# Decoder layer on eight cores: regrouped queues, angles and query scale, and the second self-attention tile's max scores moved

### What is the reference?

```python
# self-attention: 16 heads of 16, causal, ALiBi
scores = einsum("bhqd,bhkd->bhqk", q, k) / sqrt(16)
scores = where(causal, -inf, scores) + alibi_bias
x = layernorm(x + softmax(scores) @ v @ Wo.T + bo)
# cross-attention: 32 heads of 8 over ctx (64 x 128 a sequence), q and k turned by axial RoPE of pos
q, k = rope(x @ Wq, pos), rope((ctx @ Wkv)[k half], pos)
x = layernorm(x + softmax(q k / sqrt(8)) @ v @ Wout + bout)
# feed-forward, hidden 1024
x = layernorm(x + (silu(x @ wg.T) * (x @ wu.T)) @ wd.T)
```

### What was edited?

ScalarE no longer scales wq, nor GpSimd bq; the factor goes into the head columns that `spread_q` multiplies with. The angle inputs have a buffer and a transfer of their own, issued by ScalarE; the angles are the first work of VectorE, both Sin activations come ahead of the splits, and the table goes out and in on GpSimd's queue. Two small activations load the Sin and the Exp table. The orders of the loads on SyncE's queue, of ScalarE's, GpSimd's and VectorE's lists change as shown. On TensorE and VectorE all of `max_scores(S, 1)` and `maxima(S, 1)` come ahead of `scores(S, 0, 0)` and of the rotation. The diff, with the moved helpers `store_angles` and `load_angles` left out where they only change from `sp` to `pool`:

```diff
--- before.py
+++ after.py
@@ -42,8 +42,8 @@
 HPJ = 2
 JOBS = HID // P // HPJ
 ANGLES = NT * TOK * 8 // P
-PACK = {"bqk": 2 * EC, "rope_cols": 2, "s_heads": 2, "x_heads": 4, "pos": ANGLES, "mask_q": SEQ, "mask_k": SEQ,
-        "ident": P}
+PACK = {"bqk": 2 * EC, "s_heads": 2, "x_heads": 4, "mask_q": SEQ, "mask_k": SEQ, "ident": P}
+ROPE = {"rope_cols": 2, "pos": ANGLES}
 
 
 def waits_alone(eng):
@@ -211,10 +211,14 @@
 
 
     pack = sb("small_inputs", [P, sum(PACK.values())], F32)
-    part, at = {}, 0
-    for n, width in PACK.items():
-        part[n] = pack[:, at:at + width]
-        at += width
+    rope_pack = sb("rope_inputs", [P, sum(ROPE.values())], F32)
+    part = {}
+    for buf, widths in ((pack, PACK), (rope_pack, ROPE)):
+        at = 0
+        for n, width in widths.items():
+            part[n] = buf[:, at:at + width]
+            at += width
+    first_act = sb("first_act", [P, 2], F32)
     bqk = part["bqk"].rearrange("p (o c) -> p o c", o=2)
     ident, rope_cols, pos = part["ident"], part["rope_cols"], part["pos"]
     head_rows = {S: part["s_heads"][0:S.SPLIT], C: part["x_heads"][0:C.SPLIT]}
@@ -262,9 +266,9 @@
     s_cs = sem("cos_sin_loaded")
     s_set = sem("minus_half_set")
     s_vset = sem("value_buffers_set")
-    s_bq = sem("bq_scaled")
+    s_rope = sem("rope_inputs_loaded")
     s_mask = sem("masks_cast")
-    s_wq_scaled = sem("s_wq_scaled")
+    s_first = sem("first_activations")
     s_chi, s_clo = sem("ctx_high"), sem("ctx_low")
     s_angle = sem("angle_step")
     s_sines = sem("cos_sin_made")
@@ -336,6 +340,11 @@
 
     block = ctx.enter_context(nc.Block())
 
+
+    def shift_row(eng, L, t):
+        eng.wait_ge(L.mt, t + 1)
+        waits_alone(eng)
+        eng.dma_start(q3(L, t)[L.ROWS_M:L.ROWS_X], mT[t][0:L.MCOL]).then_inc(L.mrow[t], 16)
 
     @block.sync
     def _(sp):
@@ -362,11 +371,6 @@
                 sp.dma_start(to[0:2 * ROWS], both).then_inc(done, 16)
                 sp.dma_start(to[2 * ROWS:3 * ROWS], high).then_inc(done, 16)
 
-        def shift_row(L, t):
-            sp.wait_ge(L.mt, t + 1)
-            waits_alone(sp)
-            sp.dma_start(q3(L, t)[L.ROWS_M:L.ROWS_X], mT[t][0:L.MCOL]).then_inc(L.mrow[t], 16)
-
         def store(t):
             for pr in range(NP):
                 sp.wait_ge(F.new, NP * t + pr + 1)
@@ -375,19 +379,6 @@
 
         def load_late(i):
             sp.dma_start(late[i], a["late_w"][i]).then_inc(s_late[i], 16)
-
...
 
         def load_ffn(n):
             sp.dma_start(fw.raw[n], chunks(a[f"f_{n}"], EC)).then_inc(s_fw[n], 16)
@@ -406,41 +397,40 @@
             sp.dma_start(x_raw[t], chunks(a["x_T"][t], EC)).then_inc(s_x[t], 16)
 
         load_x(0)
-        for n in ("wq", "wk"):
-            sp.dma_start(s_raw[n], chunks(a[f"s_{n}"], EC)).then_inc(s_w[n], 16)
+        sp.dma_start(s_raw["wq"], chunks(a["s_wq"], EC)).then_inc(s_w["wq"], 16)
         sp.dma_start(pack[:], a["small"]).then_inc(s_pack, 16)
+        sp.dma_start(s_raw["wk"], chunks(a["s_wk"], EC)).then_inc(s_w["wk"], 16)
         load_x(1)
         sp.dma_start(s_raw["wv"], chunks(a["s_wv"], EC)).then_inc(s_w["wv"], 16)
+        sp.dma_start(biases[:], a["biases"]).then_inc(s_const, 16)
+        sp.dma_start(K3[C][:, :, 0:TOK], a["ctx_T"].rearrange("p (t n) -> p t n", t=NT)).then_inc(s_ctx, 16)
         load_late(0)
-        sp.dma_start(K3[C][:, :, 0:TOK], a["ctx_T"].rearrange("p (t n) -> p t n", t=NT)).then_inc(s_ctx, 16)
         move_rows(S, 0, 0)
         move_rows(S, 0, 1)
         load_rows(S, 0, 0)
+        move_rows(S, 1, 0)
         load_rows(S, 0, 1)
-        store_angles()
-        move_rows(S, 1, 0)
         move_rows(S, 1, 1)
-        load_angles()
         load_rows(S, 1, 0)
         load_rows(S, 1, 1)
-        shift_row(S, 0)
         sp.dma_start(stream[:].rearrange("p t r e -> p (t r) e"), chunks(a["x_tok"], NT * NP))\
             .then_inc(s_tok, 16)
+        sp.wait_ge(S.mt, 1)
+        waits_alone(sp)
         load_late(1)
+        shift_row(sp, S, 1)
         move_rows(C, 0, 1)
-        shift_row(S, 1)
         load_ffn("wg")
+        load_ffn("wu")
         load_rows(C, 0, 1)
         move_rows(C, 1, 1)
-        load_ffn("wu")
         load_rows(C, 1, 1)
         for i in range(2):
             load_ffn_down(i)
         for t in range(NT):
             move_rows(C, t, 0)
             load_rows(C, t, 0)
-        shift_row(C, 0)
-        shift_row(C, 1)
+        shift_row(sp, C, 1)
         store(0)
         store(1)
         sp.wait_ge(s_store, 16 * NT * NP)
@@ -448,6 +438,19 @@
 
     @block.gpsimd
     def _(pool):
...
         def zero_values(L, t):
             if L is C:
                 pool.wait_ge(S.pv, NP * (t + 1))
@@ -496,7 +499,6 @@
             nc.gpsimd.tensor_tensor(h_parts[j][1], hid[n % 2].rearrange("p (h n) -> p h n", h=HPJ),
                                     h_parts[j][0].bitcast(F32), ALU.subtract).then_inc(f_hlo, 1)
 
-        pool.dma_start(biases[:], a["biases"]).then_inc(s_const, 16)
         nc.gpsimd.memset(minus_half[:], -0.5).then_inc(s_set, 1)
         pool.wait_ge(s_set, 1)
         for t in range(NT):
@@ -504,8 +506,8 @@
         pool.dma_start(K3[S][S.SPLIT:S.ROWS_X].bitcast(F16), a["s_k_rows"].to_broadcast([7, NT, NG * TOK]))\
             .then_inc(S.const_rows, 16)
         pool.dma_start(q3(S, 0)[S.SPLIT:S.ROWS_M], a["q_rows"]).then_inc(S.const_rows, 16)
-        pool.wait_ge(s_pack, 16)
-        nc.gpsimd.tensor_scalar(bqk[:, 0], bqk[:, 0], S.d ** -0.5, None, ALU.mult).then_inc(s_bq, 1)
+        store_angles()
+        load_angles()
         for t in range(NT):
             ctx_input(t)
         cw.split_low(pool, nc.gpsimd, "wk")
@@ -523,15 +525,15 @@
         pool.wait_ge(s_const, 16)
         out_bias(S, 0)
         out_bias(S, 1)
+        fw.split_low(pool, nc.gpsimd, "wg", 0)
+        fw.split_low(pool, nc.gpsimd, "wg", 1)
+        zero_values(C, 0)
         inverse_deviation(S, 0, 0)
-        fw.split_low(pool, nc.gpsimd, "wg", 0)
         inverse_deviation(S, 0, 1)
-        zero_values(C, 0)
+        zero_values(C, 1)
         inverse_deviation(S, 1, 0)
-        fw.split_low(pool, nc.gpsimd, "wg", 1)
         by_cos(2)
         inverse_deviation(S, 1, 1)
-        zero_values(C, 1)
         by_cos(3)
         fw.split_low(pool, nc.gpsimd, "wd0")
         fw.split_low(pool, nc.gpsimd, "wd1")
@@ -641,35 +643,38 @@
             nc.scalar.activation(h_parts[j][0], hid[n % 2].rearrange("p (h n) -> p h n", h=HPJ),
                                  ACT.Copy).then_inc(f_hhi, 1)
 
-        act.wait_ge(s_w["wq"], 16)
-        nc.scalar.activation(s_raw["wq"], s_raw["wq"], ACT.Copy, scale=S.d ** -0.5).then_inc(s_wq_scaled, 1)
-        act.wait_ge(s_bq, 1)
-        high(0, 0)
-        high(0, 1)
-        cw.split_high(act, "wk")
-        high(1, 0)
-        high(1, 1)
+        act.dma_start(rope_pack[:], a["rope_small"]).then_inc(s_rope, 16)
+        act.wait_ge(s_set, 1)
+        nc.scalar.activation(first_act[:, 0:1], minus_half[:], ACT.Sin).then_inc(s_first, 1)
         act.wait_ge(s_angle, 9)
         nc.scalar.activation(angle[:, 3], angle[:, 0], ACT.Sin, scale=rope_cols[:, 1:2]).then_inc(s_sines, 1)
         nc.scalar.activation(angle[:, 2], angle[:, 2], ACT.Sin).then_inc(s_sines, 1)
-        plain(0)
+        nc.scalar.activation(first_act[:, 1:2], minus_half[:], ACT.Exp).then_inc(s_first, 1)
+        act.wait_ge(s_pack, 16)
+        high(0, 0)
+        high(0, 1)
+        high(1, 0)
+        high(1, 1)
+        cw.split_high(act, "wk")
         cw.split_high(act, "wv")
         sw.split_high(act, "wo")
+        plain(0)
+        shift_row(act, S, 0)
+        probs(S, 0, 0)
+        probs(S, 0, 1)
         plain(1)
         rot_high(0)
-        probs(S, 0, 0)
-        probs(S, 0, 1)
         probs(S, 0, 2)
         probs(S, 0, 3)
+        fw.split_high(act, "wg", 0)
         attn_high(S, 0, 0)
+        fw.split_high(act, "wg", 1)
         rot_high(1)
         probs(S, 1, 0)
         probs(S, 1, 1)
+        attn_high(S, 0, 1)
         for n in ("wq", "wo"):
             cw.split_high(act, n)
-        attn_high(S, 0, 1)
-        fw.split_high(act, "wg", 0)
-        fw.split_high(act, "wg", 1)
         probs(S, 1, 2)
         probs(S, 1, 3)
         attn_high(S, 1, 0)
@@ -687,6 +692,7 @@
         rot_high(3)
         fw.split_high(act, "wd0")
         fw.split_high(act, "wd1")
+        shift_row(act, C, 0)
         spread_q(C, 1)
         for k in range(C.STEPS):
             probs(C, 0, k)
@@ -875,7 +881,7 @@
         def angles():
 
             at, turns, cos, step = angle[:, 0], angle[:, 1], angle[:, 2], s_angle
-            dve.wait_ge(s_pack, 16)
+            dve.wait_ge(s_rope, 16)
             nc.vector.tensor_scalar(at, pos, rope_cols[:, 0:1], None, ALU.mult).then_inc(step, 1)
             dve.wait_ge(step, 1)
             nc.vector.tensor_scalar(turns, at, INV_TWO_PI, ROUND, ALU.mult, ALU.add).then_inc(step, 1)
@@ -891,36 +897,32 @@
             dve.wait_ge(step, 8)
```

(40 more changed lines are left out.)

### What does the profiler show before the change?

The page is one execution under the profiler, slowest core; times in us unless marked ns, Lnnn a source line. Parts: engine busy times, 40 slices in busy tenths (PEclk is TensorE's granted clock), DMA queues, the critical chain, the costliest instruction groups (busy, mean ns, idle before and its releaser), DMA issues.

```text
span 168.7 us, 3572 instructions; the slowest of 8 cores (166.0 to 168.7 us)
## 1 busy us (share of the span) xinstructions
PE 112.7 (67%) x1188; PEld 96.3 (57%) x1188; DVE 90.3 (54%) x191; ACT 54.4 (32%) x90; POOL 51.8 (31%) x61
## 2 busy tenths in 40 slices
PE   0399917009978793616254059698889999999950
PEld 0288905004656573515153048576779999999950
DVE  0016888248367766376399055625455554366352
ACT  0414330015225626411552072234551524122400
POOL 5602510069600386340308700001000445025302
PEclk9999995855599999675555556969999999999996
DMA  3883456684105948001302300000000000001001
GB/s 132 218 271 84 150 136 174 177 200 141 56 6 204 344 130 306 20 10 54 93 0 62 101 0 4 0 4 4 4 2 6 0 0 0 4 0 35 31 0 64
DMA packets 6786, 13.61 MB, mean 81 GB/s; under 512 B 1300, under 2 KB 4244, under 8 KB 6500
## 3 DMA queue, kind: packets, MB, share of 16 engines
q1 hardware_dynamic: 6544, 12.82, 25.5%
q0 software_dynamic: 224, 0.56, 1.4%
HBM read 10.67 MB, written 2.65 MB: 79 GB/s over the span
## 4 chain that ended last, share of the span: by engine, by line
PE 42%; DMA 23%; DVE 11%; issue 10%; ACT 4%; SPq 4%; POOL 3%; DVEq 1%; POOLq 0%; ACTq 0%
DMA cos_sin<-cos_sin_table 5%; PE pv L1146 5%; DMA q<-in_f_wg 4%; DMA x_split_parts<-q 4%; DMA q_rows<-x_split_parts 4%; PE chain L1031 4%; DMA s_split_parts<-k 3%; PE chain L1033 3%; PE chain L1032 3%; PE max_scores L1100 3%; DVE q L769 3%; PE max_scores L1031 2%; PE scores L1032 2%; PE max_scores L1033 2%; PE scores L1033 2%
## 5 line engine op out<-in xcount | busy, mean ns | idle before, releaser
L490 POOL TENSOR_TENSOR rstd<-rstd,minus_half 128x1 f32<-128x1 f32 x12 | 6.7, 558 | 57.8 <-DVE rstd L832 57.8
L602 ACT ACTIVATE probs<-scores 128x512 f32<-128x512 f32 x24 | 14.0, 595 | 16.9 <-PE scores L1128 16.6
L1146 PE MATMUL pv<-values,probs 128*64 128x64 f32 x384 | 17.7, 241 | 1.4 <-ACT probs L602 1.4
L1146 PEld LDWEIGHTS pv<-values,probs 128*64 128x64 f32 x384 | 15.3, 152 | 3.7 <-issue 3.1
L777 DVE TENSOR_REDUCE maxima<-max_scores 128x8 f32<-128x512 f32 x18 | 11.8, 686 | 6.8 <-PE max_scores L1100 6.8
L496 POOL TENSOR_TENSOR self_w_then_hidden<-s_k,self_w_then_hidden 128x512 fp32r<-128x512 f32 x7 | 9.0, 1290 | 13.1 <-ACT self_w_then_hidden L641 13.1
L473 POOL TENSOR_TENSOR rot<-rot,cos_sin 128x512 f32<-128x512 f32 x4 | 5.6, 1394 | 22.1 <-DMA cos_sin<-cos_sin_table 13.5
L769 DVE TENSOR_SCALAR q<-q_rows,small_inputs 96x2048 f16<-96x2048 f16 x10 | 7.2, 764 | 6.1 <-DMA q_rows<-x_split_parts 4.8
L1039 PE MATMUL chain<-q,probs 128*128 128x256 f32 x16 | 5.6, 515 | 7.1 <-ACT probs L645 7.1
L1128 PE MATMUL scores<-q,x_k 97*64 97x256 f16 x64 | 7.2, 313 | 4.5 <-DMA q<-maxima_t 4.5
L1100 PE MATMUL max_scores<-x_k,q 96*128 96x64 f16 x96 | 5.7, 224 | 6.6 <-DVE q L769 6.4
(11 more groups left out here) (168 smaller groups left out, 354.2 us busy)
## 6 DMA issues: line engine op xcount, KB each, us to landing
probs<-in_late_w SPq DMA_DIRECT2D x2, 512.0 KB, 9.0
q<-in_f_wg SPq DMA_DIRECT2D x1, 1024.0 KB, 7.4
q<-in_f_wu SPq DMA_DIRECT2D x1, 1024.0 KB, 10.4
probs<-in_f_wd SPq DMA_DIRECT2D x2, 512.0 KB, 5.0
q<-in_x_T SPq DMA_DIRECT2D x2, 256.0 KB, 5.6
s_split_parts<-q SPq DMA_DIRECT2D x4, 128.0 KB
s_split_parts<-k SPq DMA_DIRECT2D x4, 128.0 KB
q_rows<-s_split_parts SPq DMA_DIRECT2D x2, 256.0 KB, 4.1
```

What stands on the lines that cost most here:

```text
L602: nc.scalar.activation(PT[pr][:, bass.ts(x, 512)], psX[k % 2][:], ACT.Exp).then_inc(L.exp, 1)
L1146: last = nc.tensor.matmul(psO[pr][(h % 2) * SEQ:(h % 2 + 1) * SEQ, col:col + VW], PT[pr][:, bass.ts(h, SEQ)], vb(L, t)[:, pr, h * L.VS:h * ...
```

### How fast was the old version?

| | |
|---|---|
| time, median of 2 runs | 170.2 us (169.61 to 170.78) |
| the profiled execution's own time | 170.34 us |
| its span (slowest core) | 168.7 us; cores 166.0 to 168.7 |
| TensorE, VectorE, ScalarE, GpSimd busy | 112.7, 90.3, 54.4, 51.8 us |
| hardware DMA queue (SyncE's) | 12.82 MB |
| chain that ended last | TensorE 42%, DMA 23%, VectorE 11%, issue 10% |

### What was predicted before the run?

Up to 66 us a relay of small steps and transfers, not an engine's work, was taken as the bound; the early gain is nearly all lost to the gate weights' wait, so 170.2 - 1.8 = 168.4 us, range 165.0 to 171.5.

### Did it help?

Slower: a run takes 4.0% more time than it did.

The kernel became slower: 177.68 us (median of 11 runs) against 171.13 us for the kernel before (10 runs); the ratio is 1.040, 95% interval 1.037 to 1.044. The profiled execution took 177.9 us, its slowest core 176.3.

The account below looks back on a forecast made before the run.

Parts of the forecast that it names:

- the price of this collision: Before 66 us: waiting for the gate weights, with their splits ahead, loses nearly all won earlier; first rstd about 57 us.
- the sum stays at 170.2 less 1.8 us: Whole kernel: only the up weights' gain stays, 1.06 us and perhaps one more of slack, giving 168.4 us.
- The table load and the scaling of the query weights go away: Kernel start: the first projection no longer waits for ScalarE's table load and wq scaling; about 2 us won.
- The first scores at about 34 us: First tile's attention: early angles, shift row on ScalarE's queue and preloaded Exp table bring scores from 37.79 to about 34 us.
- The shift row on ScalarE's queue: Ahead of the first scores: the first tile's shift row, issued at 33.25 us behind other work, helps bring scores to about 34.
- already done: Ahead of the first scores: the second tile's max scores, some 4 us of TensorE, finished before those scores start at about 34.
- The gate weights issued at 42 us and landed at 49 to 50: End of the stage before 66 us: load behind the cross attention's moved keys, issued at 42 instead of 49.45, landing 49 to 50.
- ScalarE splits them ahead of the first `attn_high`, and GpSimd both halves ahead of the first rstd: Before the first rstd: about 1.06 us on ScalarE, 2.38 per GpSimd half plus zeroing; rstds about 57 and 61 to 62 us.
- The up weights no longer hold ScalarE ahead of `x_hi`: Near 63.85 us, just ahead of x_hi: up weights issued right behind the gate weights save 1.06 us, perhaps one more.
- The strongest way to slower: Late second tile's rows or moved keys delay all scores and the gate weights: 173 to 174 us; slower overall had chance 0.10.
- Behind 66 us all stays: Rest of the kernel after 66 us: no change expected in its time.

### Why was the prediction wrong?

The forecast was 168.4 us within 165.0 to 171.5, a small gain; measured were 177.68 us against 171.13, slower by 4.0% (3.7 to 4.4).

**The main cause** is that the split of the gate weights was moved ahead of the first tile's `attn_high` on ScalarE and ahead of the first rstd (the inverse deviation of the layer norm) on GpSimd, while the weights land only at 54.5 us. ScalarE idles 7.97 us for them; `attn_high`, whose input TensorE had finished at 49.2 us, runs at 55.51 instead of 49.63, and the second tile's `probs` start at 59.4 us instead of 51.8. With the splits put back to their places in both lists (and the zeroing of the value buffers with them), and everything else of the change kept, the kernel took 169.4 us (ratio to the kernel before 0.990, 0.980 to 1.000) against 177.7. Each list holds the stretch by itself: with ScalarE's alone put back the kernel took 179.3 us, as the first rstd then waits on GpSimd until 64.9 us; with GpSimd's alone 176.6 us (two runs). With the lists kept and the weights loaded early (issued at 32.9 us instead of 47.5) it took 173.1 us, so the late landing is most of the loss. The 2.3 us that then stay above the kernel before are not the place in the lists alone, as that load also makes the first scores 0.9 us later.

**The step that failed** is the price of this collision. The forecast said that the wait for the gate weights takes back nearly all that the start had won, so that the sum stays at 170.2 less 1.8 us; the wait took back all of it and 6.5 us more.

Point by point:

- *The table load and the scaling of the query weights go away, about 2 us at the start.* This came: TensorE starts at 4.89 us instead of 7.06. It was lost by 29 us: the first max scores (the products whose maximum is taken off the scores) start at 29.36 us, before at 25.51.
- *The first scores at about 34 us.* This came out wrong too: they start at 40.43. The first tile's max scores, which wait for its key rows, start 3.9 us later than before. With the cosine and sine table held back they started at 26.9 us instead of 28.3 (medians of the cores; 25.5 before), so its load beside the stores and loads of the rows is about half of the delay; the other half is open. The shift row on ScalarE's queue gained nothing either: issued at 34.84 us it took 5.5 us to land. And the second tile's max scores were put at some 4 us of work "already done", without their wait: their keys' load is issued at 31.88 us, no later than before (32.21), and they start at 36.83 and end at about 40.5. With them behind the first scores again, these still started only at 39.71.
- *The gate weights issued at 42 us and landed at 49 to 50.* Sized too early by the same error: issued at 47.47, landed near 54.5. The duration was about right (6.99 us against 7.36 in the kernel before).
- *ScalarE splits them ahead of the first `attn_high`, and GpSimd both halves ahead of the first rstd; nearly all that was won is lost.* The collision was seen but mis-sized, partly by the landing (54.5 us against 49 to 50). I followed only the rstd, to 57 us, and the second one, to 61 or 62; they came at 63.18 and 67.98. What I did not follow is ScalarE's list behind the wait: `attn_high`, the second half's split, `rot_high`, and then the second tile's four `probs`. Nor did I count two prices that come with it: VectorE's additions beside GpSimd's low halves (2.9 us more for two of them), and TensorE at a granted clock of 0.50 from 50 to 65 us, where it had 1.00 before (some 2 us, an estimate from the matmuls of both traces).
- *The up weights no longer hold ScalarE ahead of `x_hi`, the input of the cross attention.* True in the trace (their split at 69.13 waits for nothing), and worthless behind a stretch that ends 7.3 us later. With the splits put back `x_hi` starts 1.3 us earlier than in the kernel before (63.55 against 64.81), near the 1 us forecast; whether that is the up weights' doing was not tried apart.
- *The strongest way to slower: the second tile's rows or the moved keys come late, 173 to 174 us.* The first tile's rows came late, the second tile's did not, and the moved keys were stored at 45.71 us (40.38 before), which pushed the load of the gate weights. But with scores and keys as late and only the splits put back the kernel took 169.4 us, so this lateness by itself does not make the kernel slower than before. What it costs beside the gains of the rest of the change was not measured.
- *Behind 66 us all stays.* This held: from the start of `x_hi` to the end of the span it is 103.9 us before, 104.2 after, and 104.3 with the lists put back (167.8 less 63.55).

The order that gives the change its title, the second tile's max scores ahead of the first tile's scores, is not to blame. With it put back to the old order the kernel took 180.5 us, 2.8 us more than with the change: the gate weights' load, behind the second tile's shift row in the same queue, goes out 2.9 us later, and ScalarE waits 10.35 us instead of 7.97. That was measured with the splits at their new places; whether it gains anything with the splits at their old ones was not tried.

### What carries over to other kernels?

Where engines work through fixed lists, an item that waits for a transfer belongs behind everything whose inputs are ready before that transfer lands: read the landing time first, then the place, and follow the whole list behind the item, on every engine that has a share in it. If a move is tied to two lists (here a high half on one engine and a low half on another), undo both before you judge: ScalarE's alone gave nothing back, GpSimd's about 1 us at most, both together 8 us. And before you count a gain at the start of a relay of small steps, name the wait that ends last in the stage; here it was the load of the gate weights, and the 2.2 us won at the start were gone by 29 us.

### What did the runs show of the hardware?

A VectorE operation with both inputs in SBUF took several times as long while GpSimd worked. VectorE's timeline of the kernel after, while GpSimd's `f_wg_lo` ran from 55.74 to 60.9 us:

```profile
56.32 2.37 DVE L749 TENSOR_TENSOR rot<-rot 128x512 f32<-128x512 f32 x1
...
59.57 1.91 DVE L754 TENSOR_TENSOR k<-rot,k 128x512 f16<-128x512 f32 x1 [0.19 <-ACT k L583]
```

With ScalarE's splits alone put back, GpSimd is idle when VectorE comes to them, and the first of the two takes 0.68 us (at 50.42), the second 0.69. The first takes 2.36 to 2.38 us on all eight cores of the kernel after, and 0.68 on all eight with the splits put back. Together the two took 2.9 us longer (2.37 + 1.91 less 0.68 and 0.69), in a stretch in which the first is on the chain of waits and VectorE's next step follows right behind the second. The Trainium skill's page "SBUF — State Buffer", section "SBUF: two separate sides", says that VectorE and GpSimd share one pair of ports under an exclusive lock, which a VectorE operation with two inputs in SBUF needs only against a GpSimd operation that reads SBUF, and that the loser is held for the whole instruction of the other. The trace agrees: 2.37 against 0.68 us.

A transfer of 8 KB took 1.8 to 7.1 us from issue to landing. The second tile's shift row, alone in the queues at 42 us, took 1.8 us (kernel after); the first tile's, issued beside loads of 512 KB, took 4.4 us on SyncE's queue in the kernel before, 5.5 us on ScalarE's queue in the kernel after, and 7.1 where the load of the cosine and sine table was held back to that time. A queue of its own did not make it shorter. The Trainium skill's page "DMA: Bandwidth & Descriptors", section "Issuing engines are not separate DMA queues", says that the transfers of all issuing engines interleave on the same 16 DMA engines, and these landings agree with it.
